# The second node pass of a four-layer graph network: one block of inverse roots per step, deeper staging

### What is the reference?

```python
x = layernorm(x + L0(x))                 # N = 50000 nodes, D = 256
x = layernorm(x + L1(x))                 # three propagation rounds
# L2 (attention, 4 heads) and L3 (attention, 8 heads), each with a layernorm:
h = x @ W                                # L2
out = relu(segment_sum(h[src] * alpha) + bias)
out = out / maximum(sqrt(sum(out * out)), 1e-12)
x = layernorm(x + out)
x = layernorm(x + L3(x))                 # L3 gives 0 for a node without an edge
def layernorm(x, eps=1e-5): return (x - mean(x)) / sqrt(var(x) + eps)
```

### What does the change do?

One block `value` (128 x 4 norms x 4 rows) holds what the roots are taken of: the variances of the first and the second normalisation, the squared norm, and the variance for the repeated normalisation. It belongs to three different steps of the rows: the second normalisation runs 9 steps and the norm 7 steps behind the first. One Ln and one Exp on ScalarE and three Newton operations on VectorE serve all 16 columns. Two of the four applications of the second normalisation move to ScalarE. Buffers go from 3 to 4 slots (`rec` from 6 to 8, `h` from 2 to 4), the longest lag from 9 to 14 iterations, and the two halves of the product and of its copy become functions of their own. The loads, stores, matrix products and POOL's row operations keep their sizes. The core of the diff, without the longer runs of removed lines, which stand in the kernel above:

```diff
@@ -1751,151 +1751,219 @@
     nc = c.nc
     with c.phase() as ctx:
         sb = lambda n, shape, dt=F32: c.sb("n2_" + n, shape, dt, ctx=ctx)
...
+        x, x3, y, h = (sb(n, [P, 4, K4, D]) for n in ("x", "x3", "y", "h"))
+        rec = sb("rec", [P, 8, K4, 2 * HALF])
+        xT, square = sb("xT", [P, 2, 2, ROWS]), sb("square", [P, K4, D])
+        stats_a, stats_b = sb("stats_a", [P, K4, 6]), sb("stats_b", [P, K4, 6])
+        raw = sb("raw", [P, 2, 3, K4, 2])
+        value, log, root = sb("value", [P, 2, 4, K4]), sb("log", [P, 4, K4]), sb("root", [P, 4, 4, K4])
+        off, deviation, work = sb("off", [P, 2, 2, K4]), sb("deviation", [P, 4, K4]), sb("work", [P, 4, K4])
         turn = c.ps("n2_turn", [P, 4, 512], ctx=ctx)
         prod = c.ps("n2_prod", [P, 4, 512], ctx=ctx)
         s = signals(c, "n2_")
...
+        sent2 = [s(f"sent2_{u}") for u in range(8)]
+        loaded, sent3, senty = ([s(f"{n}{u}") for u in range(4)] for n in ("loaded", "sent3_", "senty"))
+        x2 = lambda t: rec[:, t.slot(8), :, 0:D]
+        A, B, NORM, AGAIN = range(4)
+        TO_NORM, TO_B = 7, 9
+        NB = NG + TO_B
+        stage = lambda lag, fn: (lag, NG, 1, 0, fn)
+        roots = lambda lag, fn: (lag, NB, 1, 0, fn)
+        def have(eng, what, g, per=1):
+            if not isinstance(g, int):
+                eng.wait_ge(s(what), (g + 1) * per)
+            elif g >= 0:
+                eng.wait_ge(s(what), min(g + 1, NG) * per)
         block = ctx.enter_context(nc.Block())
         @block.sync
         def _(sp):
             def load(t):
...
+                if not t.early(4):
+                    sp.wait_ge(s("x2"), t.g - 3)
+                sp.dma_start(x[:, t.slot(4), :, :], node_rows(c.a_dram, t.g)).then_inc(loaded[t.slot(4)], 16)
+            def after_others(t, slots, sent):
                 if t.last(NG):
                     sp.wait_ge(sent[(NG - 2) % slots], 16 * ((NG - 2) // slots + 1))
-                sp.wait_ge(s(done), per * t.g + per)
-                sp.dma_start(node_rows(dram, t.g), buf[:, t.slot(slots), :, :]).then_inc(sent[t.slot(slots)], 16)
+            def store_x2(t):
+                after_others(t, 8, sent2)
+                sp.wait_ge(s("prod_read"), 2 * t.g + 2)
+                sp.dma_start(node_rows(c.x2_dram, t.g), rec[:, t.slot(8), :, :]).then_inc(sent2[t.slot(8)], 16)
+            def store_x3(t):
+                after_others(t, 4, sent3)
+                sp.wait_ge(s("x3_dve"), t.g + 1)
+                sp.sem_inc(s("sending"), 1)
+                sp.wait_ge(s("x3_act"), t.g + 1)
+                sp.dma_start(node_rows(c.x3_dram, t.g), x3[:, t.slot(4), :, :]).then_inc(sent3[t.slot(4)], 16)
+            def store_y(t):
+                after_others(t, 4, senty)
+                sp.wait_ge(s("y_done"), t.g + 1)
+                sp.dma_start(node_rows(c.out, t.g), y[:, t.slot(4), :, :]).then_inc(senty[t.slot(4)], 16)
             sp.wait_ge(s("padded"), 1)
...
+            weave(sp, [stage(0, load), stage(7, store_x2), stage(13, store_x3), stage(14, store_y)])
+            for u in range(8):
+                sp.wait_ge(sent2[u], 16 * len(range(u, NG, 8)))
+            for u in range(4):
+                sp.wait_ge(sent3[u], 16 * len(range(u, NG, 4)))
+                sp.wait_ge(senty[u], 16 * len(range(u, NG, 4)))
         @block.vector
         def _(dve):
+            def newton_roots(t):
+                dve.wait_ge(s("scaled"), t.g + 1)
+                u, v = t.slot(2), t.slot(4)
+                dve.tensor_tensor(work[:, :, :], value[:, u, :, :], root[:, v, :, :], ALU.mult).then_inc(s("newton"), 1)
+                dve.wait_ge(s("newton"), 3 * t.g + 1)
+                dve.scalar_tensor_tensor(out=work[:, :, :], in0=work[:, :, :], scalar=-0.5, in1=root[:, v, :, :],
+                                         op0=ALU.mult, op1=ALU.mult).then_inc(s("newton"), 1)
+                dve.wait_ge(s("newton"), 3 * t.g + 2)
+                dve.scalar_tensor_tensor(out=root[:, v, :, :], in0=work[:, :, :], scalar=1.5, in1=root[:, v, :, :],
+                                         op0=ALU.add, op1=ALU.mult).then_inc(s("newton"), 1)
+                dve.wait_ge(s("newton"), 3 * t.g + 3)
+                if not t.early(2):
+                    have(dve, "x2", t.g - 2)
+                    have(dve, "x3_act", t.g - 2 - TO_B)
+                    have(dve, "x3_dve", t.g - 2 - TO_B)
+                if not t.early(4):
+                    have(dve, "y_done", t.g - 4 - TO_B)
+                dve.scalar_tensor_tensor(out=off[:, u, :, :], in0=raw[:, u, 0:2, :, 0], scalar=-1.0, in1=root[:, v, 0:2, :],
+                                         op0=ALU.mult, op1=ALU.mult)
+                dve.tensor_tensor(deviation[:, v, :], value[:, u, B, :], root[:, v, B, :], ALU.mult).then_inc(s("shift"), 1)
+            def values(t):
+                u = t.slot(2)
+                have(dve, "a_var", t.g)
+                have(dve, "b_var", t.g - TO_B)
+                if not t.early(2):
+                    dve.wait_ge(s("shift"), t.g - 1)
+                dve.tensor_scalar(value[:, u, 0:2, :], raw[:, u, 0:2, :, 1], LN_EPS, None, ALU.add)
+                dve.tensor_scalar(value[:, u, AGAIN, :], raw[:, u, B, :, 1], 1.0 + LN_EPS, LN_EPS ** 2, ALU.mult, ALU.add)
+                have(dve, "squared", t.g - TO_NORM)
+                dve.tensor_scalar(value[:, u, NORM, :], raw[:, u, NORM, :, 1], NORM_EPS2, None, ALU.max).then_inc(s("values"), 1)
+            def statistics(t, rows, stats, row, what, later):
+                u = t.slot(2) if later % 2 == 0 else 1 - t.slot(2)
+                for k in range(K4):
+                    last = dve.bn_stats(stats[:, k, :], rows[:, k, :])
+                last.then_inc(s(what + "_stats"), 1)
+                dve.wait_ge(s(what + "_stats"), t.g + 1)
+                if later or not t.early(2):
+                    dve.wait_ge(s("shift"), t.g + later - 1)
+                dve.sem_inc(s("held"), 1)
+                for k in range(K4):
+                    last = dve.bn_aggr(raw[:, u, row, k, :], stats[:, k, :])
+                last.then_inc(s(what + "_var"), 1)
+            def measure(t):
+                dve.wait_ge(loaded[t.slot(4)], 16 * (t.turn(4) + 1))
+                if not t.early(1):
+                    dve.wait_ge(s("a_var"), t.g)
+                dve.sem_inc(s("held"), 1)
+                statistics(t, x[:, t.slot(4)], stats_a, A, "a", 0)
             def sum_up(t):
...
+                v = t.slot(4)
+                dve.wait_ge(s("newton"), 3 * (t.g + TO_NORM) + 3)
+                if not t.early(4):
+                    dve.wait_ge(sent3[v], 16 * t.turn(4))
+                    dve.wait_ge(s("y_done"), t.g - 3)
                 for k in range(K4):
-                    last = dve.scalar_tensor_tensor(out=x3[:, v, k, :], in0=h[:, t.slot(2), k, :], scalar=rn[:, t.slot(2), k:k + 1],
+                    last = dve.scalar_tensor_tensor(out=x3[:, v, k, :], in0=h[:, v, k, :],
+                                                    scalar=root[:, (t.off + TO_NORM) % 4, NORM, k:k + 1],
                                                     in1=x2(t)[:, k, :], op0=ALU.mult, op1=ALU.add)
                 last.then_inc(s("z"), 1)
                 dve.wait_ge(s("z"), t.g + 1)
...
+                if not t.early(1):
+                    dve.wait_ge(s("b_var"), t.g)
+                dve.sem_inc(s("held"), 1)
+                statistics(t, x3[:, v], stats_b, B, "b", TO_B)
             def out(t):
...
+                q, v = t.off + TO_B, t.slot(4)
+                dve.wait_ge(s("shift"), t.g + TO_B + 1)
+                for k in range(2):
+                    last = dve.tensor_scalar(x3[:, v, k, :], x3[:, v, k, :], root[:, q % 4, B, k:k + 1], off[:, q % 2, B, k:k + 1],
+                                             ALU.mult, ALU.add)
+                last.then_inc(s("x3_dve"), 1)
+            dve.memset(raw[:, :, :, :, :], 1.0)
+            weave(dve, [roots(3, newton_roots), roots(2, values), stage(10, sum_up), stage(12, out), stage(1, measure)])
         @block.gpsimd
         def _(pool):
+            def positive(t):
+                u = t.slot(4)
+                pool.wait_ge(s("prod_read"), 2 * t.g + 2)
+                if not t.early(4):
+                    pool.wait_ge(s("z"), t.g - 3)
+                    pool.sem_inc(s("held_h"), 1)
+                    pool.wait_ge(s("squared"), t.g - 3)
+                pool.sem_inc(s("held_h"), 1)
+                pool.tensor_scalar(h[:, u, :, :], rec[:, t.slot(8), :, HALF:HALF + D], 0.0, None, ALU.max).then_inc(s("relu"), 1)
             def twice(t):
...
+                v, q = t.slot(4), (t.off + TO_B) % 4
+                pool.wait_ge(s("x3_dve"), t.g + 1)
+                pool.sem_inc(s("held_y"), 1)
+                pool.wait_ge(s("x3_act"), t.g + 1)
+                if not t.early(4):
+                    pool.wait_ge(senty[v], 16 * t.turn(4))
+                pool.sem_inc(s("held_y"), 1)
                 for k in range(K4):
```

(110 more changed lines are left out.)

40 lines of the change are left out of this document (removed).

### Where does the old version spend its time?

One profiled execution on the slowest core, in us unless ns is written; L12 is line 12 of the kernel. 1 busy time (PEld: TensorE's weight loads), 2 busy tenths in 40 slices (PEclk: granted clock), 3 DMA queues, 4 the chain that ended last, 5 costly groups with the idle time before them and its releaser, 6 DMA issues. The chain is left out here.

```text
span 6444.1 us, 85587 instructions
## 1 busy us (share of the span) xinstructions
PE 4316.1 (67%) x17854; PEld 2819.5 (44%) x17854; DVE 4661.4 (72%) x15966; ACT 2955.8 (46%) x7609; POOL 4279.6 (66%) x3928
## 2 busy tenths in 40 slices
PE   5579675338888856573222388888667777488886
PEld 3357453216666645452111255555444444244443
DVE  8878776766776767794333388888778888587776
ACT  1246364323333335463222277777634444344443
POOL 3767365647777767576888645555577777577775
PEclk8789897559999978896565577777755555588886
DMA  2542446985444448465666467777644444233332
GB/s 74 146 82 68 73 134 178 317 228 154 134 134 136 123 140 245 132 179 153 144 143 139 108 255 264 273 265 267 254 146 133 140 132 133 71 113 108 108 106 66
DMA packets 762249, 998.57 MB, mean 155 GB/s; under 512 B 353701, under 2 KB 561775, under 8 KB 749436
## 3 DMA queue, kind: packets, MB, share of 16 engines
q1 hardware_dynamic: 581916, 647.65, 32.1%
q0 software_dynamic: 180064, 348.06, 19.7%
HBM read 571.34 MB, written 480.27 MB: 163 GB/s over the span
## 5 line engine op out<-in xcount | busy, mean ns | idle before, releaser
L1601 PE MATMUL l_acc<-l_x,l_same 128*128 128x256 f32 x1200 | 416.8, 508 | 579.8 <-DMA l_x<-h_rows,l_at 485.5
L1935 PE MATMUL n_prod<-wg,n_xT 128*128 128x264 f32 x1568 | 642.7, 549 | 0.0
L1860 POOL TENSOR_SCALAR n_h<-n_rec 128x1024 f32<-128x1024 f32 x98 | 277.0, 2826 | 509.0 <-ACT n_rec L1884 509.0
L1601 PEld LDWEIGHTS l_acc<-l_x,l_same 128*128 128x128 f32 x1200 | 293.6, 257 | 677.9 <-DMA l_x<-h_rows,l_at 269.2
L1526 POOL DMA_INDIRECT l_x<-h_rows,l_at x400 | 445.7, 1114 | 131.2 <-issue 117.6
L760 PE MATMUL so_rank<-so_hot,ltri 128*128 128x256 bf16 x800 | 268.9, 336 | 342.9 <-DVE so_hot L658 337.4
L552 DVE BATCH_NORM_STATS2 n_stats<-n_x 128x6 f32<-128x256 f32 x1176 | 412.8, 413 | 45.3 <-DMA n_x<-a_rows 36.4
L1935 PEld LDWEIGHTS n_prod<-wg,n_xT 128*128 128x128 f32 x1568 | 362.3, 255 | 118.3 <-issue 35.8
L1536 POOL DMA_INDIRECT a_rows<-l_h,l_at_last x200 | 321.1, 1605 | 61.0 <-issue 60.0
L1689 DVE SCALAR_TENSOR_TENSOR l_square<-l_total 128x256 f32<-128x256 f32 x600 | 219.9, 421 | 194.2 <-ACT l_total L1647 194.2
L1647 ACT ACTIVATE l_total<-l_acc 128x1024 f32<-128x1024 f32 x150 | 152.9, 1020 | 436.4 <-PE l_acc L1601 435.7
(11 more groups left out here) (451 smaller groups left out, 14318.3 us busy)
## 6 DMA issues: line engine op xcount, KB each, us to landing
x_rows<-n_rec SPq DMA_DIRECT2D x98, 1056.0 KB
h_rows<-l_h SPq DMA_DIRECT2D x100, 512.0 KB
l_old<-h_rows SPq DMA_DIRECT2D x100, 512.0 KB
n_x<-x_in SPq DMA_DIRECT2D x98, 512.0 KB
a_rows<-n_y SPq DMA_DIRECT2D x98, 512.0 KB, 5.0
n_x<-a_rows SPq DMA_DIRECT2D x98, 512.0 KB
x_rows<-n_x SPq DMA_DIRECT2D x98, 512.0 KB
out<-n_y SPq DMA_DIRECT2D x98, 512.0 KB
```

What stands on the lines that cost most here:

```text
L1601: last = pe.matmul(acc[:, t.slot(accs), k, :], same[:, t.slot(4), k, :], x[:, t.slot(4), k, :], start=True, stop=True)
L1860: pool.tensor_scalar(h[:, u, :, :], rec[:, t.slot(6), :, HALF:HALF + D], 0.0, None, ALU.max).then_inc(s("relu"), 1)
L1935: last = pe.matmul(prod[:, k, 0:HALF], xT[:, u, f, k * P:(k + 1) * P], c.wg[:, f, :], start=False, stop=(f == 1))
```

### What were the times without the change?

| | us |
|---|---|
| median of 3 runs | 6429.88 |
| profiled execution | 6445.83 |
| its span | 6444.1 |
| busy of the span: PE, DVE, ACT, POOL | 4316.1, 4661.4, 2955.8, 4279.6 |

### What did the forecast say?

No engine was taken as full; engines waiting on each other inside a step bound the pass. Steps from 10.0 to 8.7 us save 130 us, less 20 for the deeper pipeline, net 110: 6320 us, range 6245 to 6415.

### Faster or slower?

Change in run time: -2.6%.

The kernel takes 6255.16 us, the median of 4 runs (6252.74 to 6259.31), against 6427.2 us before; the ratio is 0.9743 with a 95% interval of 0.9725 to 0.9761. It is faster by 172 us; 110 were forecast, and the time lies in the stated range.

What follows compares the result with a forecast made beforehand.

Steps and rivals of the forecast that it cites:

- What bound the pass: Pass of 98 steps of 10.0 us: no engine full; PE, ACT, DVE and POOL hold each other up inside a step.
- 130 us: Whole pass: gross saving from 1.3 us less in each of 98 steps, before the pipeline's loss.
- The step of 8.7 us: Pass: new step estimated above the largest single load, 8.2 us, with half a microsecond of waiting left.
- PE at 8.2 us: PE's product and transposes: 8.2 us a step at today's clock mixture, 6.3 at best.
- 7.6 us busy and 8.0 with waits on itself: DVE per step: busy time falls from 8.7 to about 7.6 us, some 8.0 with waits on itself.
- moving half of the applications of the second normalisation: DVE per step: loses half of four applications taking 2.21 us, so about 1.1 us.
- the small operations on VectorE hardly shrink: DVE's small operations: barely shrink, as three dependent Newton steps can't hide behind each other.
- stay near 7.7 us busy a step: ACT: ten 128x4 operations become two on 128x16, two applications of about 0.5 us come; near 7.7 us.
- The deeper pipeline: Pass: pipeline five steps deeper, which gives back about 20 us.
- The way to the slower side: PE's clock at its lower level for most of the pass: 11.6 us a step, about 6600 us; chance of slower 0.11.

### Why was the prediction right in direction and too small in size?

**What bound the pass.** The prediction said that no engine was full and that the engines held each other up: PE waiting for ScalarE's copy-out, ScalarE for PE's transposes. This was the cause. With the changed kernel's operations all in place, but the product made to wait for the copy of its own iteration again, the kernel took 6439.2 us, like the kernel before (ratio 1.0011, 0.9999 to 1.0023). With the product's loop opened, an iteration of room behind it and VectorE's shift put ahead of its sum, but not one operation fewer, the kernel before took 6268.9 us (ratio 0.9768, 0.9737 to 0.9798), 155 of the 172 us; in the pass alone 153 of 183. The main cause of the gain is the opening of the loop of product, transposes, copy and copy-out between PE and ScalarE. The prediction named the waits and gave their removal, with the lighter operations, 130 us; it did not see that it was one closed loop, whose length is the step.

**The step of 8.7 us.** The prediction set the new step above the largest load, which it took to be PE at 8.2 us, at the clock of the kernel before. This is the step that failed. The granted clock rose from 0.77 to 0.92, and to 1.00 with the loop opened alone; PE was busy 488 us for 74 steps, 6.6 us each. Of the two levels (1.2 and 2.4 GHz) the kernel before saw both within a step: PE stood 1.7 us, ran a quarter of the product in 1.30 us and later ones in up to 2.39, and these sat on the loop and made it longer. That the lower clock came with the closed loop is shown both ways: it went with the loop opened alone, and with the loop closed again in the changed kernel the clock was back at 0.79. The Trainium skill shows in "TensorE: Matmul & The Clock Gate", section "HAM oscillation — how this bites in real kernels", a kernel that waits for a transfer between bursts of matmuls and starts every burst at the lower clock. The kernel before resembles it, but its waits are 1.7 us and the clock falls inside the burst, after the first quarter. With the loop opened alone PE idled more, 24% of the time against 17%, but its waits were at most 1.1 us long, and the clock stayed at 1.00.

**VectorE.** Forecast were 7.6 us busy and 8.0 with waits on itself; 6.8 busy (500 us for 74 steps) and a regular step of 7.5 were measured. The term that was mis-sized is what is saved by moving half of the applications of the second normalisation: 1.1 us was taken from a mean of 0.56 us each (199.0 us busy for 356), but the two that stay run while POOL (GpSimd) is idle, at 0.35, so 2.2 us became 0.7 and 1.5 were saved. That the small operations on VectorE hardly shrink was right: nine interleaved Newton operations took 1.2 us from 4204.45, and three dependent ones with shift and deviation take 1.1 (4104.35 to 4105.47). With the half put back on VectorE the changed kernel took 6353.0 us, so beside the single block of roots this half is worth 98 us (87 in the pass). In the kernel with the loop opened and three separate sets of roots the same half cost 39 us (6307.6 against 6268.9; 22 in the pass), since ScalarE was then busy 589 of 600 us.

**The single block of roots.** It made nothing faster by itself. The kernel with the block and the deeper buffers, but the half still on VectorE, took 6353.0 us, 84 us more than the kernel with the loop opened alone and three sets of roots. VectorE was busy 7.8 us a step against 7.9, but idle 1.4 against 0.5: its waits on itself and a standstill at the turn of its longer loop ate more than the fewer operations gave. What the block gave was room on ScalarE, which the half then used.

**ScalarE.** It was to stay near 7.7 us busy a step and came to 6.9 (510 us for 74 steps): ten small operations, 2.5 us of rows, became two of 0.5 together, and the two applications added 1.1.

**The deeper pipeline.** Forecast was a loss of 20 us. From the last relu to the end of the pass it takes 33.5 us, 21.1 before; from GpSimd's first row of the pass to the first relu 25.1, 22.4 before. That is a loss of 15 us. The relus between them come 9.94 us apart in the mean before and 7.90 after, which saves 198 us, and 198 less 15 is the 183 us of the pass.

**What was missed on the other side.** VectorE stands still at the turns of its loop, for 3.7 to 5.1 us once in 8 steps, which the kernel before, with a shorter body of 6 steps, does not show. The mean step where the loop turns is therefore 8.1 and not 7.5 us: 0.5 us are the standstills (36 us in 74 steps), and the steps behind them, at the lower clock, are a little longer. With VectorE's loop unrolled over 16 steps the kernel took 6228.7 us. So part of the gain was given back, and the changed kernel ended 14 us ahead of the loop opened alone (30 in the pass); the 95% intervals of the two ratios, 0.9725 to 0.9761 and 0.9737 to 0.9798, overlap. The prediction's 8.7 was thus off in two directions: regular steps 1.2 us shorter, and 0.6 us more in the mean for standstills that it had no term for. That the time lies in the range, 10 us above its lower end of 6245, is in part luck: with VectorE's loop unrolled, and so fewer standstills, the time was below that end.

**The way to the slower side**, a clock at its lower level throughout, did not happen: PE's wait in a regular step went from 1.7 to 1.2 us, and the clock rose. More distance between engines does not bring this by itself: a first try that opened the same loop without room behind it took 6994.1 us at a clock of 0.68, with PE waiting 6.8 us a step for ScalarE (up to 8.3).

### What carries over to other kernels?

When no engine is full, follow one step's waits around until they come back to the instruction they started from: the length of that circle is the step. Here one iteration of lag in it was worth 155 of 172 us, and the lighter operations without it nothing. After opening it, look for the next circle, since the same move without room behind the relu made a step of 16 us of one of 10. Count a move between engines by the load of the receiver: half a normalisation on ScalarE was worth 98 us where ScalarE had room and cost 39 where it had none. Try the parts of a change alone: here the block of roots and the half each lost to the opened loop, and only together gained.

### What did the runs show of the hardware that was not expected?

**The turn of a long loop.** VectorE stood still for 3.7 to 5.1 us, waiting for nothing in the profile, at the turn of a loop of 8 steps, and in two parts of 4.6 to 5.2 and 2.8 to 3.4 us at the turn of one of 16. The loops of 6 steps, in the kernel before and in the one with only PE's loop opened, had no such wait (0.3 us of unexplained idle time from 3700 to 4600 us, and 1.0 from 3800 to 4400). 128 instructions more in front of the loop of 8 steps did not remove it. The Trainium skill says in "Runtime: NRT & Kernel Launch", section "Instruction fetch mechanics", that a taken branch to code which is no longer in the small window of fetched instructions forces a fetch before execution goes on. The standstill at the turn agrees with that. No run here shows the fetch itself, nor from which body length it begins: the loops of 6 and of 8 steps differ in their operations too.

**One operation, uneven times.** VectorE scales a 128x256 block by two columns in a record of about 0.4 us, and four in a row take 1.35 us where POOL idles. In the kernel before, beside POOL's relu, four took 2.07 and 2.31 us:

```profile
4202.76 1.35 DVE L603 TENSOR_SCALAR n_x<-n_x,n_mv,n_fac 128x256 f32<-128x256 f32 x4
```

```profile
4200.99 2.83 POOL L1860 TENSOR_SCALAR n_h<-n_rec 128x1024 f32<-128x1024 f32 x1 [4.39 <-ACT n_rec L1884]
4202.22 2.31 DVE L603 TENSOR_SCALAR n_x<-n_x,n_mv,n_fac 128x256 f32<-128x256 f32 x4
```

The first row is of the kernel with the 16 us step, the others are of the kernel before. The longer time is not spread evenly. The shortest, median and longest record (ns) of this scaling, in the kernel before, in the changed one, and in the one with the loop opened and room behind it, where it runs beside POOL's second scaling:

```profile
L603 DVE TENSOR_SCALAR n_x<-n_x,n_mv,n_fac x356: 379/409/1223, 3711.5 to 4592.2; 128x256 f32<-128x256 f32 x178
```

```profile
L1896 DVE TENSOR_SCALAR n_x<-n_x,n_root,n_off x176: 379/397/416, 3716.4 to 4419.9; 128x256 f32<-128x256 f32 x176
```

```profile
L603 DVE TENSOR_SCALAR n_x<-n_x,n_mv,n_fac x344: 381/578/656, 3702.4 to 4418.6; 128x256 f32<-128x256 f32 x172
```

Beside the one long relu the median is that of an idle POOL, and single records of up to 1.2 us raise the mean record to 0.62. Beside POOL's row of short operations the median itself is 0.58. Small operations are caught as well. In the changed kernel three on 128x8 and 128x4, issued while the relu runs, end only with it, at 4106.4 us:

```profile
4103.62 2.77 POOL L1912 TENSOR_SCALAR n_h<-n_rec 128x1024 f32<-128x1024 f32 x1 [1.96 <-ACT n_rec L1954]
...
4105.40 1.01 DVE L1849 TENSOR_SCALAR n_value<-n_raw 128x8 f32<-128x8 f32 x1
```

Where the loop was closed again the median of this operation is 0.17 us. Their 0.7 to 0.8 us in a list of groups are not a cost of that size: the sum behind them starts 0.2 us after the first of them and takes its usual 1.67 us.

The Trainium skill speaks in "VectorE: DVE Perf Modes", section "Two Vector instructions with no wait between them", of a second read interface that a two-port mode of VectorE shares with GpSimd. That fits; here it is argued from overlaps and was not tried by itself.
